# Softplus's 1+e and two row normalisations on ScalarE, gate*up kept in PSUM, in a fused scan layer

**Profile.** One profiled execution on the slowest core, in us unless ns is written; L12 is line 12 of the kernel. 1 busy time (PEld: TensorE's weight loads), 2 busy tenths in 40 slices (PEclk: granted clock), 3 DMA queues, 4 the chain that ended last, 5 costly groups with the idle time before them and its releaser, 6 DMA issues. The chain is left out here.

```text
span 991.8 us, 10458 instructions; the slowest of 8 cores (976.5 to 991.8 us)
## 1 busy us (share of the span) xinstructions
PE 824.1 (83%) x3420; PEld 454.4 (46%) x3420; DVE 743.8 (75%) x924; ACT 470.1 (47%) x758; POOL 609.8 (61%) x465
## 2 busy tenths in 40 slices
PE   3388979898988758789888847998888898989898
PEld 2243424344322213333433415776667786655455
DVE  6279999999999989996999955254665462676675
ACT  4455754666465453664766625142234221244352
POOL 3048769998989876896999946132322390164163
PEclk9759858889755557856999977898999998999799
DMA  7522633263162820602411019421434159346001
GB/s 215 117 65 71 153 100 68 88 160 116 39 142 85 217 70 1 159 22 63 97 43 33 1 41 324 123 64 53 149 108 115 43 178 246 78 87 178 2 2 43
DMA packets 69798, 98.10 MB, mean 99 GB/s; under 512 B 7024, under 2 KB 29808, under 8 KB 69744
## 3 DMA queue, kind: packets, MB, share of 16 engines
q1 hardware_dynamic: 69744, 97.44, 36.5%
HBM read 68.51 MB, written 25.17 MB: 94 GB/s over the span
## 5 line engine op out<-in xcount | busy, mean ns | idle before, releaser
L469 POOL TENSOR_TENSOR s_hc<-s_h,s_C_in 128x512 f32<-128x512 f32 x256 | 331.6, 1317 | 100.4 <-DVE s_h L766 89.8
L635 ACT ACTIVATE s_dt_ps<-s_dt_ps,s_negA 128x512 f32<-128x512 f32 x256 | 168.0, 660 | 155.5 <-PE s_dt_ps L933 154.5
L949 PE MATMUL s_dtx_ps<-s_both_in,s_spread 64*128 64x512 f32 x256 | 144.5, 598 | 68.8 <-DVE s_dtxB L749 50.7
L933 PE MATMUL s_dt_ps<-s_both_in,s_spread 64*128 64x512 f32 x256 | 159.8, 624 | 19.7 <-DVE s_h L766 19.6
L749 DVE TENSOR_TENSOR s_dtxB<-s_dtx_ps,s_B_in 128x512 f32<-128x512 f32 x224 | 150.0, 670 | 33.1 <-PE s_dtx_ps L949 32.6
L766 DVE TENSOR_TENSOR_SCAN s_h<-s_dt_ps,s_carry,s_dtxB 128x512 f32<-128x512 f32 x128 | 161.1, 1269 | 7.2 <-issue 7.2
L766 DVE TENSOR_TENSOR_SCAN s_h<-s_dt_ps,s_dtxB 128x512 f32<-128x512 f32 x128 | 154.9, 1210 | 2.4 <-issue 1.6
L1340 POOL TENSOR_TENSOR s_w_tail<-s_raw,s_w_head 128x1536 fp32r<-128x1536 f32 (+1 forms) x20 | 58.8, 2947 | 125.4 <-ACT s_w_head L1229 107.5
L949 PEld LDWEIGHTS s_dtx_ps<-s_both_in,s_spread 64*128 64x128 f32 x256 | 54.9, 231 | 167.0 <-DVE s_dtxB L749 97.8
L957 PE MATMUL s_y_ps<-s_hc,s_gather 128*32 128x512 f32 x512 | 97.1, 841 | 2.9 <-POOL s_hc L469 2.9
L933 PEld LDWEIGHTS s_dt_ps<-s_both_in,s_spread 64*128 64x128 f32 x256 | 58.1, 227 | 77.9 <-DVE s_h L766 69.0
(11 more groups left out here) (328 smaller groups left out, 1575.7 us busy)
## 6 DMA issues: line engine op xcount, KB each, us to landing
s_C_in<-C_s SPq DMA_DIRECT2D x32, 256.0 KB, 7.8
both_s<-s_parts SPq DMA_DIRECT2D x28, 256.0 KB, 2.7
s_both_in<-both_s SPq DMA_DIRECT2D x28, 256.0 KB, 6.2
s_k_stack<-k_s SPq DMA_DIRECT2D x12, 512.0 KB, 8.1
k_s<-s_kq_out SPq DMA_DIRECT2D x8, 512.0 KB, 3.8
s_raw<-down_w SPq DMA_DIRECT2D x15, 256.0 KB, 4.5
s_raw<-gate_w SPq DMA_DIRECT2D x14, 256.0 KB, 3.6
s_raw<-up_w SPq DMA_DIRECT2D x14, 256.0 KB, 4.0
```

Source lines behind the costliest of these rows:

```text
L469: nc.gpsimd.tensor_tensor(hc[:, w % 8], h[:, w % 8], C_in[:, it % 2, v % 4], ALU.mult).then_inc(multiplied, 1)
L635: nc.scalar.activation(decay(w), decay(w), ACT.Exp, scale=negA[:, i:i + 1]).then_inc(exp_done, 1)
L933: nc.tensor.matmul(decay(w), spread[0:64, q], both_in[0:64, u, r, :], start=True, stop=True).then_inc(dt_ready, 1)
L949: nc.tensor.matmul(dtx_ps[:, n % 2], spread[64:P, q], both_in[64:P, u, r, :], start=True, stop=True).then_inc(dtx_ready, 1)
```

**Starting point.**

- device time, 3 runs: 993.64 us median (993.64 to 996.16)
- the profiled execution: 993.55 us, span of its slowest core 991.8 us
- spans of the 8 cores: 976.5 to 991.8 us
- scans, first to last start: 54.0 to 580.1 us
- DVE busy over the span: 743.8 us (75%)
- PE / ACT / POOL busy over the span: 824.1 (83%) / 470.1 (47%) / 609.8 (61%) us

**Reference program.**

```python
def layer(x):                                      # x: (4, 1024, 512)
    x = x + mamba_block(layernorm(x))
    return x + attention(layernorm(x))             # causal, 16 heads

def mamba_block(h0):
    zxbcdt = rmsnorm(h0, norm1_w) @ in_proj_w.T
    z, x, B, C, dt_raw = split(zxbcdt)
    dt = softplus(dt_raw @ dt_proj_w.T + dt_proj_b)
    h[t] = exp(dt[t] * A) * h[t-1] + (dt[t] * x[t]) * B[t]      # 512 channels x 32 states
    y = (sum over states of h * C + x * D) * silu(z)
    h1 = h0 + y @ out_proj_w.T
    xn = rmsnorm(h1, norm2_w)
    return h1 + (silu(xn @ gate_w.T) * (xn @ up_w.T)) @ down_w.T
```

**Patch.** Three pieces of work move from VectorE to ScalarE: softplus's 1+e (8 times 128x512), the normalisation of the second half's rows (4 times 128x512, a tile each at tiles 31 to 34 of the first half, where DVE made all four at tile 33), and the LayerNorm of the first 512 rows (4 times 128x512, tiles 30 to 33 of the second half). ScalarE computes scale*x + bias, so two small operations on VectorE make -mean*scale first. In the MLP's sets gate*up is written to PSUM over the up product, and its head (ScalarE) and tail (VectorE) are read from there. PE's next up product therefore waits for the tail, where it waited for gate*up.

```diff
@@ ScalarE (act)
+                def normalise_next(s):
+                    act.wait_ge(normed, NORM_STEPS + 12)
+                    nc.scalar.activation(xb[:, s, :], xb[:, s, :], ACT.Identity, bias=shift12[:, s:s + 1],
+                                         scale=scale12[:, s:s + 1]).then_inc(normed, 1)
...
+                def soft_one(t, m):
+                    act.wait_ge(soft, SOFT_STEPS * (NC * t + m) + 1)
+                    nc.scalar.activation(one_e, mag, ACT.Copy, bias=1.0).then_inc(soft, 1)
...
+                    s = i - LN_AT
+                    if 0 <= s < NS:
+                        if s == 0:
+
+                            act.wait_ge(next_loaded, 64)
+                            for n in range(4):
+                                act.wait_ge(staged_stored[n], 16 * len(range(n, UP * len(STAGED), 4)))
+                        last = nc.scalar.activation(H[:, s, :], X[:, s, :], ACT.Identity, bias=row_shift[:, s:s + 1],
+                                                    scale=rstd_all[:, s:s + 1])
+                        if s == NS - 1:
+                            last.then_inc(row_sums, 1)
...
-                        nc.scalar.activation(persist["gu_head"][:, n, :], gu, ACT.Copy).then_inc(hidden, 1)
+                        nc.scalar.activation(persist["gu_head"][:, n, :], o_ps[:, 1, :], ACT.Copy).then_inc(hidden, 1)
...
+                        if 0 <= i - TURN_AT + 5 < NS:
+                            normalise_next(i - TURN_AT + 5)
...
@@ VectorE (dve)
+                def both_shifts():
+
+                    dve.wait_ge(normed, NORM_STEPS + 11)
+                    nc.vector.scalar_tensor_tensor(row_shift[:, :], mean_all[:, 0:NS], -1.0, rstd_all[:, 0:NS], ALU.mult, ALU.mult)
+                    nc.vector.scalar_tensor_tensor(shift12[:, :], mom[:, :, 0], -1.0, scale12[:, :], ALU.mult, ALU.mult).then_inc(normed, 1)
...
-                def soft_one(t, m):
-                    dve.wait_ge(soft, SOFT_STEPS * (NC * t + m) + 1)
-                    nc.vector.tensor_scalar(one_e, mag, 1.0, None, ALU.add).then_inc(soft, 1)
...
-                        last = nc.vector.tensor_scalar(H[:, s, :], X[:, s, :], mean_all[:, s:s + 1], rstd_all[:, s:s + 1],
-                                                       ALU.subtract, ALU.mult)
...
-                        nc.vector.tensor_tensor(gu, gu, o_ps[:, 1, :], ALU.mult).then_inc(hidden, 1)
+                        nc.vector.tensor_tensor(o_ps[:, 1, :], gu, o_ps[:, 1, :], ALU.mult).then_inc(hidden, 1)
...
-                        nc.vector.tensor_tensor(persist["gu_tail"][:, n, :], gu, persist["gu_head"][:, n, :].bitcast(F32),
+                        nc.vector.tensor_tensor(persist["gu_tail"][:, n, :], o_ps[:, 1, :], persist["gu_head"][:, n, :].bitcast(F32),
...
-                        if i == TURN_AT - 3:
-                            for s in range(NS):
-                                normalise(1, s)
+                        if step == 11:
+                            both_shifts()
...
@@ TensorE (pe)
-                    pe.wait_ge(normed, NORM_STEPS * t + 12 + s)
+                    pe.wait_ge(normed, NORM_STEPS * t + 12 + t + s)
...
-                            pe.wait_ge(hidden, SET_STEPS * (n - 1) + 1 + bank)
+                            pe.wait_ge(hidden, SET_STEPS * n if bank else SET_STEPS * (n - 1) + 1)
```

More of the change, by code:

```diff
@@ L138, in stage12 @@
         scale12 = sb("scale12", [P, NS])
+        shift12 = sb("shift12", [P, NS])
+        row_shift = sb("row_shift", [P, NS])
         dtr_head = sb("dt_raw_head", [P, TT], F32R)
@@ L627, in _ @@
                         soft_exp(0, 0)
+                        soft_one(0, 0)
                         soft_ln(0, 0)
@@ L664, in _ @@
                                 soft_exp(half, m)
+                            if after == SOFT_ONE:
+                                soft_one(half, m)
                             if after == SOFT_LN:
@@ L793, in first_half @@
                                                 persist["u0_head"][:, c, :].bitcast(F32), ALU.subtract).then_inc(y_tail_done, 1)
[L794 to L800, removed]
-                        last = nc.vector.tensor_scalar(H[:, s, :], X[:, s, :], mean_all[:, s:s + 1], rstd_all[:, s:s + 1],
-                                                       ALU.subtract, ALU.mult)
-                        if s == NS - 1:
-                            last.then_inc(row_sums, 1)
                     s, j = divmod(i - ROWS_AT - NC - 1, NC)
@@ L844, in _ @@
                 tail_dt_raw(0)
-                soft_one(0, 0)
                 soft_guard(0, 0)
@@ L877, in _ @@
                             after = i - AT[half, f"dt{m}"]
-                            if after == SOFT_ONE:
-                                soft_one(half, m)
                             if after == SOFT_GUARD:
```

**Predicted.** The prediction took VectorE to pace the scan, with GpSimd close behind; 4 us from the MLP, 6 from the first half and 3 at the LayerNorm make 13 us, from 993.6 to 981 us, between 975 and 989.

**Effect.** The edit saved 1.7% of the run time.

| | before | changed |
|---|---|---|
| device time, median | 994.3 us (993.64 to 996.16, 4 runs) | 977.53 us (975.21 to 979.04, 4 runs) |
| ratio | | 0.9828, 95% interval 0.9803 to 0.9853 |
| span of the slowest core, profiled | 991.8 us | 974.7 us |
| spans of the 8 cores | 976.5 to 991.8 us | 955.4 to 974.7 us |

A forecast was written before the change was run, and what follows sets the result against it.

The forecast's parts named there:

- VectorE sets the pace of the scan: Scan: VectorE, busy 48.46 of 50 us between 150 and 200 us, sets the pace; GpSimd stands close behind at 46.51.
- The sum of what leaves VectorE, 21.4 us: Scan: 6.8 us of 1+e, 4.1 normalisations, 4.1 LayerNorm, 7.9 from tails leave VectorE, less 1.5 for two new operations.
- ScalarE takes the work in its idle time: Scan: ScalarE gains 16 operations, below 1 us each, spread over 526 us, which its idle time holds.
- TensorE's new wait is met: MLP sets: the tail ends at 490.43 us, before TensorE begins the following up product at 491.52, so the wait is met.
- the strongest way to end slower: MLP: seven TensorE waits for the tail cost 2 us each, 14 us lost against 9 gained, 999 us; slower had chance 0.05.
- Of the MLP's 8 us only 4 come back: MLP sets: of 8 us saved only 4 count, as GpSimd is idle only 1.5 of 25 us at 525 to 550 us.
- LayerNorm 3 us: Second half of the scan: four LayerNorm rows, 4.1 us, leave VectorE, of which 3 us were counted as gain.
- First half 6 us: First half of the scan: of 9.4 us net leaving VectorE 6 count; GpSimd has 3.5 us idle in 50.

**Why the prediction was right, and where its sizes were wrong.**

Main cause of the outcome: the eight MLP tails (value minus head, made by VectorE) no longer take both operands from SBUF. So they no longer wait for GpSimd's operations, and that wait stood on the chain that paces the scan. With gate*up in PSUM alone, nothing moved to ScalarE, the kernel came to 981.84 us against 992.94, by the ratio 10 of the 17 us (6 to 14 by its interval). The tails fell from 11.9 to 5.4 us in the mean of the cores, the time from the first to the last gate*up from 110.1 to 101.6, and the second half of the scan (the second 512 tokens) from 261.6 to 253.2 us. All 64 tails of the kernel before ended 0.55 us after a GpSimd operation did. The longest kind took 3.61 us for a 0.66 us operation, ending 0.54 us after three gapless GpSimd operations, with TensorE idle for 3.93 us.

**VectorE sets the pace of the scan, so what leaves it shortens the scan.** Right in the second half: VectorE's busy time there fell by 10.7 us (244.2 to 233.5) and the half by 12.1. In the first half it was right to less than half: 9.5 us of busy time, 3.8 of length.

**The sum of what leaves VectorE, 21.4 us.** Good: 9.5 and 10.7 are 20.2 us. The tail at the duration of an undisturbed one (forecast 0.69 us, measured 0.67) was the right price, though it was taken from one row, and the forecast named the two SBUF operands but not GpSimd as what stretched the others. That they stood at 1672 ns was true of the slowest core; the eight cores had 1083 to 1672. The two small operations that make -mean*scale cost 0.3 us and not 1.5, but the guard of the softplus (the next VectorE operation in its chain, with two SBUF operands) grew from 662 to 802 ns on the slowest core: 1.0 of 6.8 us only moved to it.

**ScalarE takes the work in its idle time.** Its price was right, 633 ns for a 1+e and 804 to 806 ns for a row, but it wasn't free. The scans' waits for the decay's exponential, which ScalarE makes, grew from 1.0 to 4.2 us, and to 4.4 with 1+e alone moved. A 1+e between the softplus's exponential and its logarithm makes the decay's exponential 0.2 to 0.5 us later, and VectorE, with less to do, comes to that burst earlier. Average idle time (29 of 50 us busy) says nothing of a burst.

**TensorE's new wait is met.** Right: in the changed kernel each of TensorE's seven next up products begins 1.08 to 1.09 us after the tail has ended. With that wait alone, and the tails at their long duration, the time was 0.9995 of before (0.9961 to 1.003); the strongest way to end slower had put 14 us on it.

**Of the MLP's 8 us only 4 come back, since GpSimd is nearly full.** This is the step that was mis-sized: gate*up in PSUM alone gave 10 us, 8.4 of them in the second half. The reading took 1.5 us of idle time in 25 as a limit to one half of the gain. No row stood behind that half. Over the whole of the MLP's sets, 110.5 us from the first to the last gate*up on the slowest core, GpSimd was idle for 9.4 us, room for all of it (7.1 of 110.1 us in the mean of the cores). Some of that idle time was made by the stretched tails themselves: behind the tail of 3.61 us GpSimd stood idle for 2.42. And GpSimd's own operations waited behind tails: 48 of them took 1.71 to 1.77 us in place of some 1.28, and its busy time in the sets fell from 103.0 to 101.2 us when the tails read PSUM. Only now is the room used up: GpSimd is idle for 0.4 of 101.8 us there.

**LayerNorm 3 us.** Right: the part of the second half before the first gate*up, where the rows stood, became 2.8 us shorter with the moves to ScalarE alone and 3.7 us in the changed kernel. With the moves alone the second half as a whole came out only 0.7 us shorter, as the MLP's sets took 112.3 us in place of 110.1 and their tails 13.8 in place of 11.9. That spread is not shown to be an effect of the moves: with the longer wait alone the sets took 112.1 us.

**First half 6 us.** Too high: the half became 3.8 us shorter, and 1.4 with the 1+e alone moved, where VectorE lost 5.8. Three causes are seen. The scans wait 3.2 us more for ScalarE's exponentials (1.0 to 4.2 us). Where TensorE is granted 1.2 GHz, a tile with a projection chunk takes it 2.30 us and VectorE waits 0.48 us in it; taking a 0.40 us operation out left the tiles at 2.30. And GpSimd: with 14 us of its work left out the half became 3.2 us shorter. The length also went with TensorE's clock from core to core: 250.0 to 251.3 us at 0.79 of full speed, 259.3 at 0.74. How the 2.5 us that are missing beyond ScalarE's 3.2 (9.5 less 3.8 is 5.7) divide between TensorE and GpSimd is open, as leaving out a third of the projections' products lowered TensorE's clock from 0.77 to 0.70, left its busy time at 229 us, and so could not tell. The two misses have opposite signs, 2 us too many here and 4 to 6 too few at the MLP, so it is partly luck that 981 us came so near 977.5.

**What to carry to other kernels.**

Before counting an operation's cost, look at its shortest, median and longest duration: one whose mean is far above its minimum, at the same shape, may be waiting inside itself, and the profile counts that as busy time (a tail took 692 to 3616 ns on the slowest core). Here, on VectorE with both operands in SBUF beside a busy GpSimd, that wait was removed without removing the operation, by keeping one operand in PSUM. Idle time of the engine next in line has to be summed over the whole stage, and asked what makes it, before it is taken as a limit. Work moved to an engine with idle time still has to be placed: ask whose result it delays in the burst where it lands, and whether the engine that was relieved now arrives there first.

**What the runs showed that was not expected.**

- A blocked VectorE operation is usually served after the GpSimd operation that was running, and then holds up the next one: 53 of 64 tails, with the next GpSimd operation at 1.71 to 1.77 us behind 48 tails. But 9 of the 64 waited through three GpSimd operations in a row, one of them for 3.07 us.
- So removing the wait helps both engines: in the MLP's sets VectorE's tails gave up 6.6 us and GpSimd's busy time fell by 1.8.
- The time in the tails differs between equal cores: the eight tails took from 8.7 us (core 0, second half 258.9 us) to 13.4 us (core 4, 265.0 us) in one execution of the same program. With the tails reading PSUM the second halves of all eight cores lie between 248.5 and 250.7 us.
- Leaving out a third of the projections' products in the first half did not lower TensorE's busy time (228.7 to 228.9 us): its granted clock fell from 0.77 to 0.70 of full speed, that is, it spent more of the time at 1.2 GHz.
